# Second recurrence: eight input products made on GpSimd from rows of B, its products with C made two at a time, carries on ScalarE, two weight parts split in layer one

### Which function is being tuned?

```python
L0: x = x + ga * attn(layernorm(x)...); x = x + gb * switch_moe(layernorm(x)...)
L1, attn:
    dt = softplus(dt_raw @ dt_proj_w.T + dt_proj_b)
    def step(state, inp):
        dt_t, u_t, b_t, c_t, g_t = inp
        a = a_base[None] * (0.5 + g_t)[..., None]
        decay = jnp.exp(dt_t[..., None] * a)
        state = decay * state + dt_t[..., None] * b_t[:, None, :] * u_t[..., None]
        y_t = jnp.sum(state * c_t[:, None, :], axis=-1) + D_param * u_t
        return (state, y_t)
    y = y * silu(zb); return y @ out_proj_w.T
L1, ffn, for each of 16 experts e and the shared one:
    y += combine[e] * ((silu(x @ w_gate[e]) * (x @ w_up[e])) @ w_down[e])
```

### What does the change do?

GpSimd makes `dbu` for eight turns (7, 13, 19, 27, 37, 52, 57, 61), three or four turns ahead, from a row of B that goes to memory and comes back spread over the partitions; TensorE's spread of these rows and VectorE's product are left out. GpSimd's two products with C of a turn are one instruction of 128x1024. The carries are made by ScalarE, one instruction for two turns, after the decays. The weight parts 0 and 1 of nine are loaded earlier, and both their parts are made by GpSimd after the dispatch of layer one. The columns of the projection are laid out so that a whole row of B stands in the buffer that the rows are stored from.

```diff
+WD_FIRST = 2
+SPLIT_AT = {18 + 4 * k: k for k in range(WD_FIRST, WD_PARTS)}
+POOL_DBU = {7: 4, 13: 10, 19: 14, 27: 23, 37: 33, 52: 48, 57: 54, 61: 58}
+BY_POOL = {ahead: q for q, ahead in POOL_DBU.items()}
+B_ROW_AT = {4: 13, 10: 19, 14: 27, 23: 37, 33: 52, 48: 57, 54: 61}
...
@@ sync
+            def b_row(q):
+                j = list(POOL_DBU).index(q)
+                sp.wait_ge(b_rows_kept, 16 * (q // NS + 1))
+                if j:
+                    sp.wait_ge(*turn("dbu{}", list(POOL_DBU)[j - 1]))
+                sp.dma_start(B_ROW[:], b_rows[q:q + 1, :].partition_broadcast(P)).then_inc(b_loaded, 16)
...
@@ tensor
+                pe.wait_ge(*upto(f"sc{n}", i))
                 for c in range(DI):
-                    pe.wait_ge(*upto(f"sc{n}_{c}", i))
...
-                if q != 1:
+                if q != 1 and q not in POOL_DBU:
                     spread_b(q)
...
@@ scalar
+                if q > 1 and n % CARRY_TURNS == 1 and (i < LAST or n == 1):
+                    carry(q - CARRY_TURNS)
+            def carry(q):
+                i, n = divmod(q, NS)
+                k, w = 2 * (n + 1 - CARRY_TURNS), 2 * CARRY_TURNS
+                act.wait_ge(*upto(f"st{n}_1", i))
+                A(CARRY[:, k:k + w], ST[:, k % ST_RING:k % ST_RING + w, N - 1], ACT.Copy).then_inc(...)
...
@@ vector
                     if q >= ST_RING // DI:
-                        dve.wait_ge(*carried(q - ST_RING // DI))
+                        dve.wait_ge(*turn("sc{}", q - ST_RING // DI))
+                        if q - ST_RING // DI < LAST * NS:
+                            dve.wait_ge(*carried(q - ST_RING // DI))
...
             for q in range(NQ):
-                if q + 1 < NQ:
+                if q + 1 in DVE_TURNS:
                     dbu(q + 1)
...
@@ gpsimd
+            pool.wait_ge(*upto("dispatch", NT - 1))
+            for k in range(WD_FIRST):
+                pool.wait_ge(wd_loaded[k], 16)
+                nc.gpsimd.tensor_scalar(first_parts[:, 0, wd_part(k), :], first_raw[:, wd_part(k), :], 1.0, None, ALU.mult)...
+                pool.wait_ge(*upto("w_hi", k))
+                nc.gpsimd.tensor_tensor(first_parts[:, 1, wd_part(k), :], first_raw[:, wd_part(k), :], ..., ALU.subtract)...
             for i in range(NCH):
                 pool.wait_ge(*upto("moe_scaled", i))
...
-                for c in range(DI):
-                    pool.wait_ge(*upto(f"st{n}_{c}", i))
-                    pool.wait_ge(c_loaded[q % C_RING], 16 * (q // C_RING + 1))
-                    if q >= LAG:
-                        pool.wait_ge(*turn(f"y{{}}_{c}", q - LAG))
-                    mul(PRC[:, (2 * q + c) % PR_RING, :], ST[:, (2 * q + c) % ST_RING, :], CBR[:, q % C_RING, :])...
+                a, b = (DI * q) % PR_RING, (DI * q) % ST_RING
+                pool.wait_ge(*upto(f"st{n}_1", i))
+                pool.wait_ge(c_loaded[q % C_RING], 16 * (q // C_RING + 1))
+                if q >= LAG:
+                    pool.wait_ge(*turn("y{}_1", q - LAG))
+                mul(PRC[:, a:a + DI, :], ST[:, b:b + DI, :], CBR[:, q % C_RING, :].unsqueeze(1).to_broadcast([P, DI, N]))...
+            def dbu(q):
+                i, n = divmod(q, NS)
+                j = list(POOL_DBU).index(q)
+                pool.wait_ge(b_loaded, 16 * (j + 1))
+                pool.wait_ge(*upto("du_1", i))
+                if j:
+                    pool.wait_ge(*turn("st{}_1", list(POOL_DBU)[j - 1]))
+                mul(DBU_POOL, B_ROW[:].unsqueeze(1).to_broadcast([P, DI, N]), DU[:, :, i * N:(i + 1) * N])...
-            def carry(q): ... nc.gpsimd.tensor_copy(CARRY[:, k:k + w], ST[...]) ...
...
                 if q in SPLIT_AT:
                     split(SPLIT_AT[q])
+                if q in BY_POOL:
+                    dbu(BY_POOL[q])
                 times_c(q)
```

More of the change, by code:

```diff
@@ L91 @@
 WD_PARTS, WD_STEP = 9, 6
-SPLIT_AT = {18 + 4 * k: k for k in range(WD_PARTS)}
-RAW_AT = {24 + 4 * k: k + 2 for k in range(WD_PARTS - 2)}
+WD_FIRST = 2
+SPLIT_AT = {18 + 4 * k: k for k in range(WD_FIRST, WD_PARTS)}
+RAW_AT = {24 + 4 * k: k + 2 for k in range(WD_FIRST, WD_PARTS - 2)}
 CARRY_TURNS = 2
@@ L111, with dbu_slot @@
 ONE_BANK = 30
+POOL_DBU = {7: 4, 13: 10, 19: 14, 27: 23, 37: 33, 52: 48, 57: 54, 61: 58}
+BY_POOL = {ahead: q for q, ahead in POOL_DBU.items()}
+B_ROW_AT = {4: 13, 10: 19, 14: 27, 23: 37, 33: 52, 48: 57, 54: 61}
+DVE_TURNS = [q for q in range(NQ) if q not in POOL_DBU]
+def dbu_slot(q):
+    return DI * ((DVE_TURNS.index(q) - len(DVE_TURNS) + 1) % (DBU_RING // DI))
 def b_bank(q):
@@ L119, in b_before @@
 def b_before(q):
-    return next((p for p in range(q - 1, -1, -1) if b_bank(p) == b_bank(q)), None)
+    return next((p for p in range(q - 1, -1, -1) if b_bank(p) == b_bank(q) and p not in POOL_DBU), None)
 ROUTE_SCALE = 2.826
@@ L322, in sequences @@
         [("dtg_0", 0), ("dtg_1", 0), ("bc_hi", LAST), ("bc_r1", LAST), ("dbu0", 0)])
+    for k in range(WD_FIRST):
+        add(pool, [("w_hi", k), ("w_lo", k)])
     add(pool, each_chunk("x_moe"), [("bc_lo", 0), ("du_0", 0), ("du_1", 0)])
@@ L340, in sequences @@
                 act.append(("bc_mid", MID_AT[q]))
-            pe += [("b0", 0), ("b1", 0)] if q == 0 else [(f"b{n}", i)] if q > 1 else []
+            if n == 1 and 1 < q and i <= LAST:
+                act.append((f"carry{NS // CARRY_TURNS - 1}", i - 1))
+            elif n % CARRY_TURNS == 1 and n > 1 and i < LAST:
+                act.append((f"carry{n // CARRY_TURNS - 1}", i))
+            pe += [("b0", 0), ("b1", 0)] if q == 0 else [(f"b{n}", i)] if q > 1 and q not in POOL_DBU else []
             if q < LAG:
@@ L374, in sequences @@
             act.append((f"h_hi{(m - 1) % (E1 + 1)}", (m - 1) // (E1 + 1)))
-        if q + 1 < NQ:
+        if q + 1 < NQ and q + 1 not in POOL_DBU:
             dve.append((f"dbu{(q + 1) % NS}", (q + 1) // NS))
@@ L378, in sequences @@
             dve += [(f"st{n}_0", i), (f"st{n}_1", i)]
-            pool += [(f"sc{n}_0", i), (f"sc{n}_1", i)]
+            if q in BY_POOL:
+                pool.append((f"dbu{BY_POOL[q] % NS}", BY_POOL[q] // NS))
+            pool.append((f"sc{n}", i))
             if q in STEP_POOL:
@@ L383, in sequences @@
                 pool.append(("bc_lo", LO_AT[q]))
-            if n % CARRY_TURNS == CARRY_TURNS - 1:
-                pool.append((f"carry{n // CARRY_TURNS}", i))
         side_add("dve", q)
@@ L442, in build @@
         c_rows = nc.dram_tensor("c_rows", (NQ, N), f32, kind="Internal").ap()
-        c_rows_kept = sem("c_rows_kept")
+        b_rows = nc.dram_tensor("b_rows", (NQ, N), f32, kind="Internal").ap()
+        c_rows_kept, b_rows_kept, b_loaded = map(sem, ["c_rows_kept", "b_rows_kept", "b_loaded"])
         c_loaded = [sem(f"c_loaded{k}") for k in range(C_RING)]
@@ L487, in build @@
         ASIDE = sb("aside", [P, 2 * N])
+        with nc.sbuf_tensor("w_first", [P, 2 * WD_FIRST * WD_STEP * P], f32r) as W_FIRST:
+            pass
+        W_FIRST_RAW = sb("w_first_raw", [P, 2 * WD_FIRST * WD_STEP * P])
+        B_ROW = sb("b_row", [P, N])
         CARRY = sb("carry", [P, DI * NS])
@@ L507, in area @@
         def area(at, n):
+            if at >= WD_AT:
+                return over_arena(f"area{at}", at, n, f32)
             return ARENA[:, at:at + n]
@@ L621, in build, with weights, dbu_at @@
         w_parts = [w.rearrange("p (k m) -> p k m", k=WM) for w in (over_arena("w_hi", whi_at, WM * P, f32r), wd_flat)]
+        first_parts = W_FIRST[:].rearrange("p (s k m) -> p s k m", s=2, m=P)
+        first_raw = W_FIRST_RAW[:].rearrange("p (s k m) -> p s k m", s=2, m=P)[:, 1]
+        DBU_POOL = area(WD_AT, DI * N).rearrange("p (c t) -> p c t", c=DI)
+        def weights(part, k):
+            return first_parts[:, part, k, :] if k < WD_FIRST * WD_STEP else w_parts[part][:, k, :]
+        def dbu_at(q):
+            return DBU_POOL if q in POOL_DBU else DBU[:, dbu_slot(q):dbu_slot(q) + DI, :]
         at = 16400 + 3 * DI * T
@@ L698, in _ @@
             sp.dma_start(w2B, wB2_in).then_inc(wb_loaded, 16)
+            for k in range(WD_FIRST):
+                sp.dma_start(first_raw[:, wd_part(k), :], wD_in[:, wd_part(k), :]).then_inc(wd_loaded[k], 16)
             sp.wait_ge(*upto("g", LAST))
@@ L711, in keep_c_rows @@
                 sp.dma_start(c_rows[i * NS:(i + 1) * NS, :], ch(R1, i)[NS:2 * NS]).then_inc(c_rows_kept, 16)
+                sp.dma_start(b_rows[i * NS:(i + 1) * NS, :], ch(R1, i)[3 * NS:4 * NS]).then_inc(b_rows_kept, 16)
+            def b_row(q):
[4 more added lines that the diff above has]
+                sp.dma_start(B_ROW[:], b_rows[q:q + 1, :].partition_broadcast(P)).then_inc(b_loaded, 16)
             def c_row(q):
@@ L718, in c_row @@
                 if q >= C_RING:
-                    sp.wait_ge(*turn("sc{}_1", q - C_RING))
+                    sp.wait_ge(*turn("sc{}", q - C_RING))
                 sp.dma_start(CBR[:, q % C_RING, :], c_rows[q:q + 1, :].partition_broadcast(P)).then_inc(c_loaded[q % C_RING], 16)
             def raw_weights(k):
```

(57 more changed lines are left out.)

### What does the profiler show before the change?

How to read it: one execution, slowest core, us unless ns; L and a number is a source line. 1 busy time by engine, 2 the same in 40 slices (tenths; PEclk the granted TensorE clock), 3 DMA queues, 4 the chain that set the end, 5 groups by cost and what they waited for, 6 DMA issues and landing times.

```text
span 633.8 us, 6680 instructions
## 1 busy us (share of the span) xinstructions
PE 559.3 (88%) x1866; PEld 313.0 (49%) x1866; DVE 518.6 (82%) x712; ACT 368.3 (58%) x619; POOL 402.3 (63%) x354
## 2 busy tenths in 40 slices
PE   6999999999999777987869778879887999999997
PEld 3443333576687423432323233334343677788885
DVE  1799997556879687899999999999995968866674
ACT  4843467875041798658656555655564577655553
POOL 1668873640001102699999999999974657766664
PEclk9799998997999997899979899899998999999999
DMA  7000004500210002223223333332223433535340
GB/s 262 1 1 1 2 0 197 225 1 2 69 66 1 1 9 82 84 66 84 74 60 91 105 98 96 110 95 74 93 73 113 130 106 119 167 115 148 105 116 17
DMA packets 23796, 51.59 MB, mean 81 GB/s; under 512 B 2896, under 2 KB 3184, under 8 KB 23248
## 3 DMA queue, kind: packets, MB, share of 16 engines
q1 hardware_dynamic: 23760, 51.17, 24.9%
HBM read 49.83 MB, written 1.33 MB: 81 GB/s over the span
## 4 chain that ended last, share of the span: by engine, by line
PE 49%; POOL 16%; DVE 15%; issue 10%; ACT 9%; DMA 1%; POOLq 0%; DVEq 0%; SPq 0%
PE ps L1180 20%; POOL arena L2155 13%; DVE arena L2075 5%; PE ps L1115 4%; DVE arena L2050 2%; PE ps L857 2%; PE ps L811 2%; PE ps L963 2%; PE ps L812 2%; PE ps L775 2%; PE ps L980 1%; DVE arena L1798 1%; PE ps L870 1%; PE ps L896 1%; PE ps L899 1%
## 5 line engine op out<-in xcount | busy, mean ns | idle before, releaser
L2155 POOL TENSOR_TENSOR arena<-arena 128x512 f32<-128x512 f32 x184 | 227.7, 1271 | 29.5 <-DVE arena L2075 16.5
L2075 DVE TENSOR_TENSOR_SCAN arena<-ps,carry,arena 128x512 f32<-128x512 f32 x128 | 156.7, 1267 | 0.0
L1613 ACT ACTIVATE ps<-arena,abase 128x512 f32<-128x512 f32 x128 | 88.3, 691 | 87.5 <-DVE arena L2075 87.5
L1115 PE MATMUL ps<-arena,core 128*128 128x512 f32 x256 | 129.7, 625 | 9.4 <-POOL arena L2155 8.7
L2311 POOL TENSOR_TENSOR h_lo<-arena,h_hi 128x512 fp32r<-128x512 f32 x68 | 88.7, 1305 | 56.3 <-ACT h_hi L1663 55.8
L1180 PE MATMUL ps<-x_parts,w_hi 128*128 128x512 f32 x272 | 106.3, 421 | 16.5 <-ACT arena L1647 14.3
L2050 DVE TENSOR_TENSOR arena<-ps,arena 128x1024 f32<-128x1024 f32 x64 | 76.9, 1203 | 3.5 <-PE ps L1220 3.3
L1115 PEld LDWEIGHTS ps<-arena,core 128*128 128x128 f32 x256 | 49.2, 199 | 59.0 <-POOL arena L2155 29.3
L2143 DVE TENSOR_TENSOR ps<-ps,arena 128x512 f32<-128x512 f32 x62 | 43.2, 696 | 38.9 <-PE ps L1180 30.7
L1180 PEld LDWEIGHTS ps<-x_parts,w_hi 128*128 128x128 f32 x272 | 51.4, 189 | 40.8 <-POOL arena L2155 12.1
L1677 ACT ACTIVATE arena<-ps 128x512 f32<-128x512 f32 x52 | 31.0, 597 | 41.4 <-PE ps L1180 41.2
(11 more groups left out here) (272 smaller groups left out, 1017.3 us busy)
## 6 DMA issues: line engine op xcount, KB each, us to landing
arena<-c_rows SPq DMA_DIRECT2D x64, 256.0 KB, 3.1
arena<-weight_rows SPq DMA_DIRECT2D x64, 256.0 KB, 3.3
arena<-in_wB SPq DMA_DIRECT2D x2, 2048.0 KB, 12.7
arena<-in_wD SPq DMA_DIRECT2D x8, 384.0 KB, 4.1
arena<-in_cstB SPq DMA_DIRECT2D x1, 1368.0 KB, 6.0
wC<-in_wC SPq DMA_DIRECT2D x1, 1056.0 KB, 17.0
x<-in_x SPq DMA_DIRECT2D x4, 256.0 KB, 4.7
arena<-slot_rows SPq DMA_DIRECT2D x4, 256.0 KB, 3.9
```

The lines of the kernel that those rows point to most:

```text
L1115: mm(bank(c + 2 * (i % 2)), CORE_("eye"), PRC[:, (2 * q + c) % PR_RING, :], start=False, stop=(n == NS - 1)).then_inc(*done(f"y{n}_{c}", i))
L1613: A(bank(6 + c), ch(DTG[:, c, :], i), ACT.Exp, scale=ABASE[:, c * NS + n:c * NS + n + 1]).then_inc(*done(f"dec{n}_{c}", i))
L2075: nc.vector.tensor_tensor_scan(ST[:, k % ST_RING, :], bank(6 + c), DBU[:, (2 * q + c) % DBU_RING, :], CARRY[:, k:k + 1], ALU.mult, ALU.add ...
L2155: mul = lambda o, a, b: nc.gpsimd.tensor_tensor(o, a, b, ALU.mult)
```

### How long did it take before?

| | us |
|---|---|
| median of 3 runs | 635.05 (629.62 to 635.32) |
| the profiled execution | 635.62 |
| its span in the profile | 633.8 |
| busy PE / DVE / ACT / POOL | 559.3 / 518.6 / 368.3 / 402.3 |

### What was expected?

VectorE was taken to bound the recurrence, GpSimd close behind, TensorE the expert stage after. With VectorE ending 9 us earlier and GpSimd 2 to 3, it took 6 us: 635 - 6 = 629 us, 8 chances in 10 for 622 to 636.

### What happened to the run time?

The edit hardly moved the run time (+0.32%).

The changed kernel takes 635.38 us (median of 22 runs, 632.93 to 636.76), the kernel before 634.41 us (22 runs, 629.42 to 635.63). The ratio is 1.0032, with a 95% interval of 1.0017 to 1.0048: slower by 0.3%, where 629 us were forecast. The profiled execution took 636.23 us, with a span of 634.3 us.

A forecast was written before the change was run, and what follows sets the result against it.

The forecast's parts named there:

- What bounds the stage: From 390 to 480 us: VectorE sets the recurrence's end, GpSimd close behind; TensorE, 4 to 7 us idle, sets the expert stage.
- VectorE's term: In the recurrence, VectorE loses eight input products of 1.12 us each, so 9.0 us leave the path.
- GpSimd's sum: On GpSimd: carries 5 us, split 3.5 and wide products 7 saved, 18.6 added; +3 us against 5.5 us idle late.
- run ahead within the ring of four turns: In the recurrence, VectorE can end 9 us earlier and lead within four turns, while GpSimd ends 2 to 3 us earlier.
- Wide products, carries and the early split: Wide products save GpSimd 0.12 us a turn, 7 us in all; carries on ScalarE and the early split cost nothing.
- The strongest way to slower: A wide GpSimd product with repeated operand takes 2.77 us, adding 34 us, about half absorbed: 650 us; slower by over 1%: 0.11.

The follow-up runs named there:

- five well placed input products: The changed kernel with GpSimd making the input products of turns 7, 45, 52, 57 and 61 only: 629.55 us, ratio 0.9936.

### Why was the prediction wrong?

**The main cause.** Five of the eight input products were given to GpSimd at turns 4 to 33, where it was already full. Each held it for 2.32 us, which used up what the change saved on it, so that its products with C came hardly earlier than before (0.6 us at turn 37), and TensorE's queue, which waits for them in order, held VectorE back. That took away what VectorE had gained: its busy time fell by 8.3 us over the recurrence, its waits for TensorE's spread of a row of B rose from 3.3 to 10.9 us (all its waits from 3.5 to 11.7), and the last scan started at 480.7 us instead of 480.6. The proof is a kernel in which VectorE made these five products itself and GpSimd made five of the same size that nobody read. It took 635.58 us, the changed kernel 635.38, and the same kernel without the five 630.91.

**What bounds the stage** was read half right. The forecast said that VectorE sets the end of the recurrence with GpSimd close behind. For the last 30 us that is so. From 330 to 450 us GpSimd had 0.2 us of idle time in 120 in the kernel before, and from 375 to 450 us the chain of waits ran through it almost alone. The forecast named GpSimd full there and then drew nothing from it. The last 30 of these 120 us, with GpSimd's busy time as the fifth engine's:

```profile
420.00:450.00 30.00, 25.13 (x68) 11.03 (x67) 30.00 (x27) 17.44 (x29) 29.77 (x30) 1.00 0.27 89
```

**VectorE's term**, eight products of 1.12 us that leave the path (9.0 us), had the right size. With 15 of GpSimd's other operations cut down to 8 columns the changed kernel took 625.51 us, 8.3 us under the kernel before (633.85 beside it). With only the last three products on GpSimd the kernel took 630.91 us, 2.9 us less than with none.

**GpSimd's sum**, 3 us more work over the stage against 5.5 us of idle time at its end, was near enough: its own terms give 2.4 (64 times 0.12 is 7.7, not 7), and its busy time from 240 to 480 us went from 217.6 to 218.3 us. The step that failed is the one behind it, that this idle time, which lies behind turn 54, can pay for work at turns 4 to 33, and that until then VectorE could "run ahead within the ring of four turns". A sum over a stage hides when the work falls due. By turn 37 GpSimd had lost as much as it had gained: it ended its products with C of that turn at 396.1 us (in its timeline the products that start at 385.65 us run for 10.47 us without a break), before at 396.7, where the copy to `carry` follows them:

```profile
390.54 6.21 POOL L2155 TENSOR_TENSOR arena<-arena 128x512 f32<-128x512 f32 x5
396.67 0.21 POOL L2280 COPY carry<-arena 128x4 f32<-128x4 f32 x1
```

VectorE started turn 37 at 386.0 us, 2.6 us earlier than before, and that was all the lead there was. It then waited 5.5 us for a spread, because TensorE takes its queue in order and stood before the sum of turn 34. GpSimd ended the product with C of turn 34 at 388.0 us, so the ring of scans would have let VectorE go on at 388.4, when its own scans of turn 37 ended; the queue of a third engine was the tighter limit. The product of turn 37 tipped this over: without it on GpSimd the wait was gone and the recurrence took 223.0 us instead of 227.7, of which the median of the time (632.75 us) shows 2.6.

**The half clock** was not in the forecast. TensorE, which had worked 0.58 us of 4 while it waited, was granted 0.50 of its clock for the next 6 us, and a sum took 3.78 us instead of 1.88. The output product behind it took 1.91 us instead of 1.02 and the spread 0.63 instead of 0.38, so by these rows an estimate of its share is 3 us of the 5.5; no run measured it by itself. It is not new with the change: in the kernel before a sum at 325.9 us took 3.78 us too, after TensorE had waited 2.9 us for GpSimd.

**TensorE's order is not the root.** With the spread one turn earlier in the queue the changed kernel took 633.91 us, 1.5 us less, but no different from the kernel before (ratio 0.9970 to 1.0012). In its trace, of an execution that was unusually quick at 629.36 us, the waits for the spread fell from 10.9 to 1.1 us and 8.4 us came back as waits for ScalarE's decays.

**Wide products, carries and the early split.** Wide products did shorten GpSimd's turn, from 2.45 to 2.32 us. But all three parts without any input product on GpSimd took 633.83 us against 633.78 for the kernel before, and with five well placed input products narrow instead of wide ones took 629.82 us against 629.55. In the time they brought nothing by themselves: they made room on GpSimd that it did not need at that load. The early split ran at 174 to 183 us, in idle time of GpSimd, and the addition that follows it started at 198.6 us, as before.

**The strongest way to slower**, a wide product of 2.77 us, did not come: it takes 2.35 us.

**What would have been faster.** Six products at turns 7, 30, 45, 52, 57 and 61 took 627.56 us (ratio 0.9899, 0.9878 to 0.9920). Six at turns 7, 13, 19, 27, 37 and 61 took 637.07 us. What stays open is which turns are worth it one by one: turn 7 is among both sixes, and without turn 37 alone the kernel with seven took 632.75 us.

### What carries over to other kernels?

When work moves to an engine that is nearly full, add up both engines' work turn by turn and not over the stage: idle time at the end pays for nothing that falls due earlier. Find in the trace where the receiving engine waits for the giving one, and put the work just there. An engine that is behind delays others not only through the buffer that it fills, but through every in-order queue that holds a wait for it ahead of unrelated work.

### What did the runs show of the hardware?

A two-input float32 product of 128x1024 took 2.35 us on GpSimd and 1.20 us on VectorE (there with one operand in PSUM), a ratio of 1.96. The Trainium skill's page "GPSIMD Engine Reference", section 3.1, gives 1.96 for an addition of 2048 columns; the trace agrees.

VectorE's scans did not slow down beside GpSimd's wide products: their median was 1257 ns after and 1262 before, and after the change a pair took 2.44 us at 253.03 us, where GpSimd stood idle, and two pairs 4.79 us at 454.12 us beside its wide products. The Trainium skill's page "Perfetto Trace Analysis", section "Optimizing Scalar/DVE Operations", warns that moving work from VectorE to GpSimd may not help since they share a read port. No run here shows such a cost in these scans; what made the move useless was the work already in GpSimd's queue.

On GpSimd the durations overlap: two narrow products show 1.27 us each but start 1.22 us apart, a wide one shows 2.35 us and the next starts 2.32 us later. By durations the wide form seems to save 0.19 us a turn, by starts it saves 0.13.
